# Projection by thirds, seven half-row buffers, and queries normalised on GpSimd

**Profile.** The page is one execution under the profiler, slowest core; times in us unless marked ns, Lnnn a source line. Parts: engine busy times, 40 slices in busy tenths (PEclk is TensorE's granted clock), DMA queues, the critical chain, the costliest instruction groups (busy, mean ns, idle before and its releaser), DMA issues.

```text
span 8435.7 us, 190473 instructions
## 1 busy us (share of the span) xinstructions
PE 7588.8 (90%) x70400; PEld 4898.4 (58%) x70400; DVE 7407.1 (88%) x11015; ACT 6651.4 (79%) x13815; POOL 7174.6 (85%) x6846
## 2 busy tenths in 40 slices
PE   6579999999999999999999999999999999999998
PEld 3245556556556655655655566565555656555555
DVE  7679889988988998898898899889989888988986
ACT  2378888888888888888888888888888888888885
POOL 4388888888888888888888888888888888888885
PEclk7689999999999999999999999999999999999999
DMA  3610000000000000000000000000000000000002
GB/s 84 160 44 7 15 7 15 8 6 16 7 15 7 15 7 6 15 8 15 7 18 24 8 15 8 15 7 7 15 7 15 7 15 7 7 15 7 8 6 86
DMA packets 311172, 160.64 MB, mean 19 GB/s; under 512 B 219534, under 2 KB 305124, under 8 KB 308196
## 3 DMA queue, kind: packets, MB, share of 16 engines
q1 hardware_dynamic: 310244, 148.46, 6.4%
HBM read 85.48 MB, written 62.91 MB: 18 GB/s over the span
## 4 chain that ended last, share of the span: by engine, by line
PE 27%; POOL 22%; DVE 21%; issue 16%; ACT 12%; DMA 0%; SPq 0%; DVEq 0%; POOLq 0%; ACTq 0%
DVE weights L785 9%; PE rotating_ps L645 8%; POOL pair L849 6%; DVE inverse_ps L775 5%; ACT weights_T L716 4%; POOL weights L843 4%; PE second_ps L1173 4%; PE rotating_ps L649 3%; POOL quad L851 3%; PE out_ps L660 3%; PE rotating_ps L631 3%; ACT weights L699 2%; POOL oct L855 2%; DVE f_top L1407 2%; DVE f_ntop L1412 2%
## 5 line engine op out<-in xcount | busy, mean ns | idle before, releaser
L716 ACT ACTIVATE weights_T<-rotating_ps 128x512 f32<-128x512 f32 x4096 | 2511.3, 613 | 1209.0 <-PE rotating_ps L649 1191.1
L699 ACT ACTIVATE weights<-rotating_ps,score_unit 128x512 f32<-128x512 f32 x4096 | 2895.8, 707 | 35.3 <-PE rotating_ps L631 35.3
L849 POOL TENSOR_TENSOR pair<-weights 128x1024 f32<-128x1024 f32 x1024 | 2423.1, 2366 | 485.6 <-issue 315.2
L645 PE MATMUL rotating_ps<-ident,weights 128*128 128x128 f32 x16384 | 2611.0, 282 | 241.1 <-ACT top_row L710 128.8
L645 PEld LDWEIGHTS rotating_ps<-ident,weights 128*128 128x128 f32 x16384 | 1876.4, 145 | 888.4 <-ACT weights_T L716 243.5
L758 DVE RECIPROCAL inverse_ps<-oct 128x256 f32<-128x256 f32 x1024 | 1802.7, 1760 | 386.5 <-POOL oct L855 311.7
L785 DVE CUSTOM_DVE_ANT_1 weights<-weights,inverse_ps,row_top 128x1024 f32<-128x1024 f32 x1536 | 1898.4, 1236 | 14.3 <-issue 0.7
L631 PE MATMUL rotating_ps<-k_stack,q_stack 128*128 128x512 bf16 x4096 | 1586.3, 388 | 217.8 <-ACT weights_T L716 184.5
L843 POOL TENSOR_SCALAR weights<-weights 128x1536 f32<-128x1536 f32 x1024 | 1508.9, 1474 | 94.7 <-ACT weights L699 8.9
L649 PE MATMUL rotating_ps<-top_row,minus_ones 128*128 128x512 bf16 x4096 | 1569.2, 383 | 0.0
L775 DVE TENSOR_TENSOR inverse_ps<-inverse_ps,pair 128x512 f32<-128x512 f32 x2048 | 1427.3, 697 | 125.0 <-DVE row_top L785 2.9
(11 more groups left out here) (215 smaller groups left out, 8030.6 us busy)
## 6 DMA issues: line engine op xcount, KB each, us to landing
scratch_qstack<-part SPq DMA_DIRECT2D x128, 128.0 KB
scratch_kstack<-part SPq DMA_DIRECT2D x128, 128.0 KB
k_stack<-scratch_kstack SPq DMA_DIRECT2D x16, 1024.0 KB, 5.1
q_stack<-scratch_qstack SPq DMA_DIRECT2D x512, 32.0 KB, 1.8
scratch_values<-values SPq DMA_DIRECT2D x16, 512.0 KB, 7.3
head_values<-scratch_values SPq DMA_DIRECT2D x16, 512.0 KB, 6.0
f_rope_in<-in_rope SPq DMA_DIRECT2D x64, 128.0 KB, 2.2
x_tiles<-in_x SPq DMA_DIRECT2D x8, 512.0 KB, 7.5
```

The source lines that it names most:

```text
L645: pe.matmul(out[:, j * P:(j + 1) * P], w[n % NW][:, c * P:(c + 1) * P], const["ident"][:, :], start=(j == 0), stop=False, is_transpose=Tru ...
L699: act.activation(w[n % NW][:, j * G:(j + 1) * G], bank(("S", 8 * n + j))[:, :], ACT.Square, scale=keep["unit"][:, tile, h:h + 1]).then_inc ...
L716: act.activation(pt[m % NPT][:, :], bank(("T", m))[:, :], ACT.Exp).then_inc(s["emptied"], 1)
L849: pool.tensor_tensor(pair[:, :], d[:, 0:Q2], d[:, Q2:HALF], ALU.mult).then_inc(s["pairs"], 1)
```

**Timings so far.**

| | before |
|---|---|
| time, median of 3 runs | 8449.44 us (8446.2 to 8456.08) |
| profiled execution, own time / span | 8437.41 / 8435.7 us |
| TensorE busy | 7588.8 us (90%) |
| VectorE busy | 7407.1 us (88%) |
| GpSimd busy | 7174.6 us (85%) |
| ScalarE busy | 6651.4 us (79%) |
| chain that ended last, by engine | PE 27%, POOL 22%, DVE 21%, issue 16%, ACT 12% |
| granted TensorE clock, mean | 0.973 |

**Reference program.**

```python
# first branch, 16 heads of 16 columns
def yat(x, w, b, alpha):
    dot = x @ w
    dist = sum(x*x, -1) + sum(w*w, 0) - 2*dot
    return (dot*dot / (dist + EPS) + b) * scale          # scale = c ** alpha
q, k, v = (yat(xn, w_, b_, a_) for each of q, k, v)      # split into heads
sq = (q @ k.T) ** 2
w = softmax(sq / (qn + kn - 2*sq + EPS))                 # qn, kn: row sums of q*q, k*k of the same row
attn = concat_heads(w @ v) @ wo + bo
# second branch, twice: windowed attention, 8 heads of 64, windows of 128 rows, then a gated MLP
q, k, v = split(shift(x) @ wqkv)
q, k = l2norm(q) * q_scale, l2norm(k) * k_scale          # per head
q, k = rotary_xpos(q, k)
x = x + local_attention(q, k, v) @ wo
x = x + gated_mlp(layernorm(shift(x)))
```

**Change tried.** In the first stage each part is stored once (three stores a block) into three buffers instead of two. The quotient moves from VectorE to GpSimd, bias and scale from VectorE to ScalarE, which writes the fp32 value and its high part with one instruction each; for the value tiles the distance base and the scaling go to ScalarE. The norms take one matmul a block, gathered transposed over a group and turned back by four transposes. In the main stage the three full row buffers become seven half-row buffers, one key stack is held instead of two, scores run 16 steps ahead instead of 14, and the row of maxima, the transposes, the value products and the fold come two steps later, so that a score piece is written where a piece 28 steps older was transposed. The stacking is now done on loading: eight loads for each query tile, and eight for each of the eight key pieces of a head. In the second branch GpSimd multiplies the queries by their inverse norms (so the exponential takes no scale), the maximum is reduced negated (one small VectorE instruction for each group of heads drops out), and several pieces get other slots.

The diff, cut to its core:

```diff
-            b = (k - 1) % 2
+            b = (k - 1) % 3
             sp.wait_ge(s["low"], k)
-            for blk, part in enumerate(part_order[n]):
-                sp.dma_start(dram[n + "stack"][c * HPC:(c + 1) * HPC, blk * DH:(blk + 1) * DH, g * G:(g + 1) * G],
+            for part in range(PARTS):
+                sp.dma_start(dram[n + "stack"][c * HPC:(c + 1) * HPC, part * DH:(part + 1) * DH, g * G:(g + 1) * G],
                              t["parts"][part][:, b, :]).then_inc(s[f"parts{b}_stored"], 16)
 
 
...
+    def quotient(k):
+
+        b = k % 2
+        pool.wait_ge(s["inv"], k + 1)
+        pool.tensor_tensor(dsq[:, k % 3, :], dsq[:, k % 3, :], den[:, b, :], ALU.mult).then_inc(s["y0"], 1)
...
+        pool.tensor_tensor(r1[:, b, :], y[:, b, :], parts[0][:, k % 3, :], ALU.subtract).then_inc(s["rest0"], 1)
...
-        dve.scalar_tensor_tensor(out=den[:, b, 0:D], in0=ps[b][:, 0:D], scalar=-2.0, in1=t["wrow"][:, :],
+        dve.scalar_tensor_tensor(out=den[:, b, 0:D], in0=dot_ps[i % 4][:, 0:D], scalar=-2.0, in1=dd[:, i % 3, 0:D],
                                  op0=ALU.mult, op1=ALU.add).then_inc(s["v_den"], 1)
         dve.wait_ge(s["v_den"], i + 1)
-        dve.tensor_scalar(den[:, b, 0:D], den[:, b, 0:D], t["xsq"][:, i:i + 1], None,
-                          ALU.add).then_inc(s["v_dist"], 1)
-        dve.wait_ge(s["v_dist"], i + 1)
         dve.reciprocal(den[:, b, 0:D], den[:, b, 0:D]).then_inc(s["v_inv"], 1)
...
-        dve.wait_ge(s["inv"], k + 1)
         if k >= 2:
-            dve.wait_ge(s["y_sq"], k - 1)
-            dve.wait_ge(s["rest0"], k - 1)
-        else:
-            dve.wait_ge(s["v_done"], T)
-        dve.tensor_tensor(y[:, b, :], dsq[:, b, :], den[:, b, :], ALU.mult).then_inc(s["y0"], 1)
-        dve.wait_ge(s["y0"], k + 1)
-        dve.tensor_scalar(y[:, b, :], y[:, b, :], t["bcol"][n][:, c:c + 1], scale[:, i:i + 1],
-                          ALU.add, ALU.mult).then_inc(s["y"], 1)
...
+    def scale_values(i):
+        b = i % 2
+        act.wait_ge(s["v_y0"], i + 1)
+        act.activation(y[:, b, 0:D], y[:, b, 0:D], ACT.Copy, scale=t["scale"][:, 2:3]).then_inc(s["v_scaled"], 1)
+
+    act.wait_ge(s["w_sums"], 1)
+    act.wait_ge(s["x_norm"], T)
+    act.wait_ge(s["power"], POWER_OPS)
+    def prepare_values(i):
+        if i >= 3:
+            act.wait_ge(s["v_den"], i - 2)
+        act.activation(t["dd"][:, i % 3, 0:D], t["wrow"][:, :], ACT.Identity,
+                       bias=t["xsq"][:, i:i + 1]).then_inc(s["v_dist"], 1)
+        act.wait_ge(s["v_dot"], i + 1)
+        if i >= 3:
+            act.wait_ge(s["v_y0"], i - 2)
+        act.activation(dsq[:, i % 3, 0:D], dot_ps[i % 4][:, 0:D], ACT.Square).then_inc(s["v_sq"], 1)
+
+    prepare_values(0)
     for i in range(T):
-        b = i % 2
-        act.wait_ge(s["v_dot"], i + 1)
-        if i >= 2:
-            act.wait_ge(s["v_y0"], i - 1)
-        act.activation(dsq[:, b, 0:D], ps[b][:, 0:D], ACT.Square).then_inc(s["v_sq"], 1)
+        if i + 1 < T:
+            prepare_values(i + 1)
+        if i:
+            scale_values(i - 1)
+    scale_values(T - 1)
 
...
+    def finish(k):
+
+        g, i, n, c = BLOCKS[k]
+        b = k % 2
+        bias, scale = t["bcol"][n][:, c:c + 1], t["scale"][:, i:i + 1]
+        act.wait_ge(s["y0"], k + 1)
+        if k >= 2:
+            act.wait_ge(s["rest0"], k - 1)
+        if k >= 3:
+            act.wait_ge(s[f"parts{k % 3}_stored"], PARTS_STORED * (k // 3))
+        if k < 2:
+            act.wait_ge(s["v_done"], T)
+            act.wait_ge(s["w_sums"], 4)
+        act.activation(y[:, b, :], dsq[:, k % 3, :], ACT.Identity, bias=bias, scale=scale).then_inc(s["y"], 1)
+        act.activation(parts[0][:, k % 3, :], dsq[:, k % 3, :], ACT.Identity, bias=bias, scale=scale).then_inc(s["high"], 1)
...
+        pe.matmul(ps[6][0:H, :], t["sel"][:, (1 - c) * HPC:(1 - c) * HPC + H], t["ysq"][:, k % 2, :],
+                  start=(k % 4 == 0), stop=(k % 4 == 3)).then_inc(s["norm_ps"], 1)
...
-NW = 3
+NW = 7
 NROT = 3
 NPT = 6
-SCORES = 14
-ROW, TURN, WEIGH = 9, 10, 12
-TAKE_OUT, FOLD = 20, 21
+SCORES = 16
+ROW, TURN, WEIGH = 11, 12, 14
+TAKE_OUT, FOLD = 22, 23
...
-    return {"kst": [sb(f"k_stack{i}", [P, S], BF16) for i in range(2)],
+    return {"kst": sb("k_stack", [P, S], BF16),
...
-            "w": [sb(f"weights{i}", [P, S]) for i in range(NW)],
+            "w": [sb(f"weights{i}", [P, HALF]) for i in range(NW)],
...
+def score_piece(t, m):
+    return half_row(t, m // 4)[:, m % 4 * G:(m % 4 + 1) * G]
...
+    def load_keys(h, j):
+
+
+        if h:
+            sp.wait_ge(s["filled"], SLOT["S", 8 * (NT * h - 1) + j] + 1)
+        if 4 * h + j // 2:
+            sp.wait_ge(s[f"k_loaded{j % 2}"], 16 * NB * (4 * h + j // 2))
+        for blk, part in enumerate(K_PARTS):
+            sp.dma_start(t["kst"][blk * DH:(blk + 1) * DH, j * G:(j + 1) * G],
+                         dram["kstack"][h, part * DH:(part + 1) * DH,
+                                        j * G:(j + 1) * G]).then_inc(s[f"k_loaded{j % 2}"], 16)
...
-        sp.dma_start(t["qst"][n % 4][:, :], dram["qstack"][h, :, i * P:(i + 1) * P]).then_inc(s[f"q_loaded{n % 4}"], 16)
-
-    load_head(0)
-    for n in range(3):
+        for blk, part in enumerate(Q_PARTS):
...
+    load_q(0)
+    for j in range(8):
+        load_keys(0, j)
+    for n in range(1, 3):
         load_q(n)
+    load_values(0)
...
-        if i == 0 and n < N and n % NT == 3 and n // NT + 1 < H:
-            load_head(n // NT + 1)
+        if i == 0 and n < N and n % NT == 4 and n // NT + 1 < H:
+            load_values(n // NT + 1)
+        if piece(st + SCORES - 9) and piece(st + SCORES - 1) and (st + SCORES - 1) // 8 % NT == 0:
+            load_keys(*divmod((st + SCORES - 1) // 8 // NT * 8 + (st + SCORES - 1) % 8, 8))
...
-PE_X_TURN, PE_K_DOT, PE_Q_DOT, PE_V_DOT, PE_Q_TURN, PE_K_TURN = 0, 4, 8, 16, 23, 25
-PE_SIMS, PE_S_TURN, PE_PV, PE_O_TURN, PE_WO = (28, 36), (44, 48), (52, 54), 58, 60
-PE_SHIFT, PE_H_TURN, PE_GATES, PE_LAST_GATES, PE_UP, PE_LAST_UP, PE_DOWN = 1, 9, (11, 12), 14, 16, 20, (21, 24)
-ACT_XT, ACT_K, ACT_Q, ACT_V, ACT_QT, ACT_KT = 1, 5, 9, 18, 24, 26
-ACT_EXPS, ACT_ST, ACT_OT = ((32, 33), (40, 41)), (45, 49), 59
-ACT_NORM, ACT_HT, ACT_GATES, ACT_LAST_GATES, ACT_GELU = 7, 10, 13, 15, 16
-DVE_SSQ, DVE_TOPS, DVE_SUMS, DVE_SCALE, DVE_X1 = 13, (32, 40), 45, 58, 63
-DVE_STATS, DVE_GATE, DVE_LAST_GATE, DVE_X2 = 4, 20, 22, 27
-POOL_SEAM, POOL_ROPE, POOL_NORMS, POOL_Q, POOL_K = 0, 2, (14, 15), (16, 17, 18), (19, 20, 21, 22)
+PE_X_TURN, PE_K_DOT, PE_Q_DOT, PE_V_DOT, PE_Q_TURN, PE_K_TURN = 0, 4, 6, 16, 23, 26
+PE_SIMS, PE_S_TURN, PE_PV, PE_O_TURN, PE_WO = (29, 37), (44, 48), (52, 54), 58, 60
+PE_SHIFT, PE_H_TURN, PE_GATES, PE_LAST_GATES, PE_UP, PE_LAST_UP, PE_DOWN = 1, 7, (9, 10), 14, 16, 20, (21, 24)
+ACT_XT, ACT_K, ACT_Q, ACT_V, ACT_QT, ACT_KT = 1, 5, 7, 18, 24, 27
+ACT_EXPS, ACT_ST, ACT_OT = ((33, 34), (40, 41)), (45, 49), 59
+ACT_NORM, ACT_HT, ACT_GATES, ACT_LAST_GATES, ACT_GELU = 7, 8, 11, 15, 16
+DVE_SSQ, DVE_TOPS, DVE_SUMS, DVE_SCALE, DVE_X1 = 11, (33, 40), 45, 57, 63
+DVE_STATS, DVE_GATE, DVE_LAST_GATE, DVE_X2 = 3, 20, 22, 28
+POOL_SEAM, POOL_ROPE, POOL_NORMS, POOL_Q, POOL_K = 0, 2, (14, 15), (16, 17, 18, 20), (19, 20, 21, 22)
...
-                           ACT.Exp, bias=f["ntop"][:, h:h + 1], scale=f["rinv"][:, h:h + 1],
+                           ACT.Exp, bias=f["ntop"][:, h:h + 1],
...
-            dve.tensor_reduce(f["top"][:, 2 * hp + e:2 * hp + e + 3:2],
+            dve.tensor_reduce(f["ntop"][:, 2 * hp + e:2 * hp + e + 3:2],
                               ps[e][:, :].rearrange("p (c n) -> p c n", c=2)[:, :, cols],
-                              AX.X, ALU.max).then_inc(s["tops"], 1)
-        hs4 = slice(2 * hp, 2 * hp + 4)
-        dve.wait_ge(s["tops"], 4 * i + hp + 2)
-        dve.scalar_tensor_tensor(out=f["ntop"][:, hs4], in0=f["top"][:, hs4], scalar=-1.0,
-                                 in1=f["rinv"][:, hs4], op0=ALU.mult, op1=ALU.mult).then_inc(s["neg_top"], 1)
+                              AX.X, ALU.max, negate=True).then_inc(s["neg_top"], 1)
...
             pool.wait_ge(s["sq_sums"], i + 1)
-            if i:
-                pool.wait_ge(s["exps"], FH * i)
...
+            pool.wait_ge(s["rinv"], RSQRT_OPS * (i + 1))
             pool.wait_ge(s["roped"], i + 1)
+            pool.tensor_tensor(q3, q3, rinv[:, 0:FH].unsqueeze(2).broadcast_to([P, FH, FD]),
+                               ALU.mult).then_inc(s["q_rot"], 1)
```

More of the change, by code:

```diff
@@ L134 @@
 HPC = P // DH
-PARTS_STORED = 16 * NB
+PARTS = 3
+PARTS_STORED = 16 * PARTS
 def project_tensors(nc, ctx):
@@ L150, in project_tensors @@
          "xsq": sb("x_norms", [P, T]), "sq_junk": sb("sq_junk", [P, 2, D]), "xsq_T": sb("xsq_T", [P, DC, G]),
-         "dd": sb("dist_base", [P, 2, G]), "dsq": sb("dot_sq", [P, 2, G]), "den": sb("dist", [P, 2, G]),
+         "dd": sb("dist_base", [P, 3, G]), "dsq": sb("dot_sq", [P, 3, G]), "den": sb("dist", [P, 2, G]),
```

(146 more changed lines are left out.)

135 lines of the change are left out of this document (64 added, 71 removed).

**After the run.** The kernel now needs 0.73% more time.

The changed kernel takes 8514.71 us (median of 4 runs, 8495.54 to 8520.52) against 8447.82 us (median of 4 runs, 8445.51 to 8456.08): 1.0073 times as long, 95% interval 1.0055 to 1.0092. It is slower by 0.7%. The profiled execution has a span of 8518.9 us against 8435.7.

What follows compares the result with a forecast made beforehand. It held no main-stage engine full, each waiting for the others in turn. Terms: 8449 - 80 - 18 - 155 + 45 + 25 = 8266, a little more from moved pieces, so 8250 us, range 8070 to 8430.

Steps and rivals of the forecast that it cites:

- First stage: First stage: blocks fall from 7.8 to 5.3 us without the store wait, 80 us less; value tiles about 18 us less.
- start of the main stage: Main stage's start: all keys load ahead of the second query tile, costing 25 us.
- Split loads: Head changes: issuing 64 key loads takes 40 us against about 28 available; 3 us for each of 15 heads, 45 us.
- adverse case: Small loads stall each head 20 us or more, three PSUM banks make depth gain nothing: about 8650 us, slower 0.09.
- Deeper buffers: Main stage: two more steps between engines take up part of their waits; 2% of 7,800 us, 155 us less.
- Moved pieces: Pieces moved to other slots: a little more gain, taking the sum from 8266 to 8250 us.

**Why the kernel got slower, and where the prediction failed.**

The forecast was 8250 us (8070 to 8430), faster; the time was 8514.7 us, 0.7% slower than before.

**The main cause** is that the new main stage has two stalls on TensorE that the old one had not. (The main stage runs 16 heads of 32 row tiles in steps, eight a tile; 64 steps make one window of the second branch, and a step's place among them is its slot.) At each change of head 64 small key loads have to be issued by SyncE at 0.50 us each, 4 us a key piece, while a piece is used up in a step of 1.9 us: the tile there takes 25.2 us instead of 14.6, 159 us over 15 changes. With the keys stored stacked and fetched in one load a piece that tile fell to 14.6 us, and the kernel took 8391.5 us, though the main stage's first exponential came 24 us later. And the transpose of the normalised rows was put into the very slot in which ScalarE normalises them; TensorE stood still for 2.0 us in every window. With the first half of the gated MLP back at its old slots the kernel took 8451.1 us, with both repairs 8322.0 us, with the old depth besides 8247.2 us. So the change did save some 200 us elsewhere; the two stalls cost 193, and the depth, once they were gone, another 75.

**First stage: right, even too low.** The forecast put a block at 5.3 us instead of 7.8 and value tiles at 18 us less; measured were 4.69 us (98 us over 32 blocks) and 21 us. That waiting for the stores had held the blocks is borne out: with the keys stored eight times again a block took 5.87 us. What the third buffer and the work moved between the engines brought was not taken apart. The start of the main stage lost 32 us (from ScalarE's first squaring of a score to the first exponential 62.6 us instead of 30.2) against 25 expected. Net, the first exponential came 82.6 us earlier; the forecast's terms make 73.

**Split loads: the right mechanism, a step that failed in size.** This is the term that turned the sign. The forecast had the issue rate almost right (0.63 us a load, measured 0.50), and set 40 us for the 64 key loads of a head against 28 us from the release of the first key piece to the need for the last. By these numbers the last piece comes 12 us late; the forecast put down 3 us a head, 45 us in all, and gave no reason for the difference. Measured were 35.5 us for the 64 loads with the eight of a query tile among them, and 10.6 us a head, 159 us in all. At the first change of head TensorE waited 1.7, 0.9 and, for the last piece, 5.1 us. Behind these waits its clock was at the lower level, within that tile at all 15 changes, and at none with one load a piece. The forecast's adverse case named just this stall, at 20 us a head, and treated it as the exception.

**Deeper buffers: the step that failed in its mechanism.** The forecast read 66 us of GpSimd's and 43 us of VectorE's waiting in 1000 us (34.1 of the 43 were for GpSimd) as time that two more steps of lead would take up in part, and put 155 us down for it. VectorE's wait for GpSimd did vanish (34.1 to 4.2 us), GpSimd's own waiting did not (65.8 to 71.0 us), and the two engines left the chain that ended last. Yet the depth was worth 13 us in the changed kernel, hardly more than the spread of the runs; where the stalls were repaired, the seven half rows made it slower by 75 us. The main stage did gain most of what was expected, but not by the depth: from first to last exponential it took 7893.7 us before, 7841.2 with both repairs, and 7763.0, 131 us less than before, with the old depth besides. That comes from other parts of the change, perhaps the shorter second branch, its new slots or half rows in place of full ones; no run took these apart. What the runs show in its place is that ScalarE's time bounds the steps: with exponentials of only half the columns, 784 us less of ScalarE's work, the repaired kernel lost 298 us. That fits an exchange of three PSUM banks between TensorE and ScalarE, which no depth elsewhere lengthens, as the forecast's adverse case had it; but no run changed the number of banks, and so this is argued and not shown. No engine was full before, so waits at one of them did not say what a shorter wait would bring.

**Moved pieces: counted as a gain, measured as a loss.** The forecast gave the new slots "a little more" gain, 16 us. The first half of the MLP, moved two slots earlier, cost 64 us, by the run that put it alone back. The wait was to be read from the source: the diff moves the transpose to slot 7, where ScalarE's normalisation had stayed. What the other moves brought was not measured by itself.

**TensorE's clock: not in the forecast.** In the kernel with both repairs, TensorE found 1.88 us of work in 4 us while ScalarE was full, then had a granted clock of 0.57 in the next 4 us; the lower level came in 54 of 56 windows, at slots 40 to 43, and those slots took 9.26 us with it (7.57 in the two windows without). With the old depth TensorE had 3.47 us of work at that place, the clock stayed at 1.00, and the slots took 6.76 us. By the difference of 1.3 to 1.7 us between windows with and without it in one kernel, the clock is the larger part of the 2.4 us that the depth cost in these slots; no run changed the clock by itself. The Trainium skill, "TensorE: Matmul & The Clock Gate", section "What's actually happening", says that a clock gate set by how busy the array was recently lets the 2.4 GHz through in full or by half; the trace agrees, its record holds only the levels 1.0 and 0.5.

**Luck.** With both repairs and the old depth the kernel took 8247.2 us, beside the forecast's 8250. That is chance: this kernel has neither the depth nor the small key loads that the forecast counted.

**Open.** The queries came in eight small loads a tile in every run of the changed kernel, so what that costs is not known.

**What to carry to other kernels.**

Where stages wait for each other in a ring, a wait that goes away is worth time only if the engines that remain on the chain of waits have slack; look for the engine whose work the chain then goes through, and lighten that. Here two more steps of lead brought 13 us or cost 75, and lighter exponentials brought 298. Count small loads by the time that one queue needs to issue them, at the moment when they all come at once, against the step of the engine that uses them; and carry the difference into the sum. When a piece is moved to another slot, check each engine's order at that slot: here a consumer in the same slot as its producer held up what stood behind it for 2.0 us in every window.

**What the runs showed of the hardware.**

A load of 16 partitions keeps SyncE busy for 0.42 us (median of 1024; 0.50 us from the start of one to the start of the next), one of 128 partitions with eight times the bytes for 0.32 us (median of 128): between these two the cost goes by the load, not by its size. The Trainium skill, "DMA: Bandwidth & Descriptors", section "Anatomy of one DMA — SWDGE (gpsimd) path", puts the sequencer's dispatch at about 50 ns, for GpSimd's path; no run here shows that path, and for SyncE's the measured number stands.

TensorE can be slowed by its neighbours twice over, first by the wait and then by its clock: after three waits of 0.82, 0.19 and 1.17 us for ScalarE within 4 us, its record shows the lower level, and four transposes took 1.12 us instead of 0.60 to 0.66. Over the whole main stage the record holds 143 us at the lower level before the change, 410 us after it, and 7 us in the kernel with both repairs and the old depth.
